# The front of an eight-core attention and FFN kernel: converting weight DMAs, K, V and Q in SBUF, attention of the first token tiles among later projections

## The edit

All weights are now loaded by DMAs on GpSimd's queue that convert f32 to bf16 on the way, so VectorE's casts and the staging buffers are gone; Wq, Wk and the convolution come in slices of one output block, and the convolution's eight slices (1.5 MB of f32 each) are loaded twice. The first stage computes Q of all chunks but the convolution, K and V of the first half only, and leaves them in SBUF (`q1`, `k1`, `v1`). The attention of chunk 0 goes token tile by token tile, two heads at a time; one transposing DMA serves both heads of a pair. The second half of the convolution, of K and of V is placed between the attention steps, by the list `LATER`, and so are the projections of finished tiles. P is no longer divided by its row sum: the reciprocals are spread over the partitions by small matmuls, and the product with V is multiplied by them. What chunk 1 needs is stored to DRAM in six larger DMAs. The first four gate blocks of the FFN take tokens of tiles 0 to 3 first, then those of tiles 4 to 7.

```diff
+XORD = [0, 1, 3, 4, 6, 7, 2, 5, 8] + list(range(9, NT))
+Q_TILES = [[6, 9], [16, 18], [27, 27], [33, 33]]
+C_TILES = [9, 18, 27, 33]
+
+
 def _first_order():
     t = lambda a, b: [("t", i) for i in range(a, b)]
-    q = lambda c: [("q", c, s, ot) for s in range(2) for ot in range(8)]
-    k = lambda c: [("k", c, ot) for ot in range(8)]
-    v = lambda c: [("v", kt, half) for kt in VT[c] for half in range(2)]
-    out = t(0, 9) + q(0)
-    out += [("c", 0, 0)] + t(9, 12) + [("c", 0, 1)] + t(12, 15) + k(0) + t(15, 18) + v(0)
-    for c in (1, 2):
-        n = T0[c] + 9
-        e = [n + 3, n + 6, n + 9] if c == 1 else [n + 2, n + 4, n + 6]
-        out += [("c", c, 0)] + t(n, e[0]) + [("c", c, 1)] + t(e[0], e[1]) + q(c) + k(c) + t(e[1], e[2]) + v(c)
-    return out + [("c", 3, 0), ("c", 3, 1)] + q(3) + k(3) + v(3)
+    q = lambda c, s, a=0, b=8: [("q", c, s, ot) for ot in range(a, b)]
+    out = t(0, 6) + q(0, 0, 0, 2) + t(6, 7) + q(0, 0, 2, 4) + t(7, 8) + q(0, 0, 4, 6) + t(8, 9) + q(0, 0, 6, 8)
+    out += q(0, 1) + t(9, 12) + [("c", 0, 0)] + t(12, 15) + [("c", 0, 1)] + t(15, 18) + [("c", 0, 2)]
+    out += q(1, 0) + [("c", 1, 0)] + q(1, 1, 0, 4) + [("c", 1, 1)] + q(1, 1, 4, 8) + [("c", 1, 2)]
+    n = 18
+    for ot in range(3, 8):
+        out += [("c", 0, ot)] + t(n, n + 1) + [("c", 1, ot)] + t(n + 1, n + 2)
+        n += 2
+    for ot in range(8):
+        out += [("k", 0, ot), ("k", 1, ot)]
+        if n < NT:
+            out += t(n, n + 1)
+            n += 1
+    out += q(2, 0) + q(2, 1)
+    out += [("v", kt, half) for kt in range(6) for half in range(2)]
+    return out + q(3, 0) + q(3, 1)
...
+WOS = [62, 70, 78, 86, 94, 104, 120, 136]
+STEPS = 150
+FILL_W = [1.1, 0.95, 0.95, 0.8, 0.65, 0.5, 0.35, 0.0]
+
+
+def _later_order():
+
+    cost = {("c", 2): 1.3, ("c", 3): 0.8, ("k", 2): 1.3, ("k", 3): 0.86, ("v", 0): 1.73}
+    work = [("c", c, ot, w) for ot in range(8) for c in (2, 3) for w in range(3)]
+    work += [("k", c, ot, 0) for c in (2, 3) for ot in range(8)]
+    work += [("v", kt, half, 0) for kt in range(6, 11) for half in range(2)]
+    price = [cost[(it[0], it[1] if it[0] != "v" else 0)] for it in work]
+    total, share, n, spent = sum(price), 0.0, 0, 0.0
+    out = []
+    for s in range(STEPS):
+        if s < 128:
+            share += FILL_W[s // 16] / (16 * sum(FILL_W)) * total
+        due = [("r", s // 16 - 1, half) for half in range(2)] if s % 16 == 3 and 19 <= s <= 131 else []
+        due += [("w", WOS.index(s), half) for half in range(2)] if s in WOS else []
+        now = []
+        while n < len(work) and (spent + price[n] / 2 <= share or s >= 127):
+            now.append(work[n])
+            spent += price[n]
+            n += 1
+        while due and n and n < len(work) and work[n][0] == "c" and work[n][3] > 0:
+            now.append(work[n])
+            spent += price[n]
+            n += 1
+        out.append(now + due)
+    return out
+
+
+LATER = _later_order()
...
+        wcr = [at(f"wcr{i}", 6144 * i, 3072, BF16) for i in range(3)]
+        wv, wk, wq = at("wv", 18432, 8192, BF16), at("wk", 34816, 8192, BF16), at("wq", 51200, 8192, BF16)
+        xT = [at(f"xT{i}", 67584 + 18432 * i, 8 * XW[i], BF16) for i in range(4)]
+        ktmp_a, ktmp_b = at("ktmp_a", 135168, 8 * 772, BF16), at("ktmp_b", 188480, 8 * 640, BF16)
+        q1, k1, v1 = at("q1", 147520, 8192, BF16), at("k1", 163904, 6144, BF16), at("v1", 176192, 6144, BF16)
+        q2, k2, v2 = at("q2", 81920, 7168, BF16), at("k2", 67584, 5120, BF16), at("v2", 98304, 5120, BF16)
...
         def sync_program(sy):
-            loads = [0]
-
-            def load_weights(upto):
-
-                for p in range(loads[0], upto):
-                    kind, i = LOADS[p]
-                    if p >= 2:
-                        sy.wait_ge(s_cast, p - 1)
-                    src = fw[i] if kind == "f" else aw[i] if kind == "a" else aw[NA + i]
-                    sy.dma_start(stage[p % 2][:, :], src).then_inc(s_stage[p % 2], 16)
-                loads[0] = max(loads[0], upto)
-
             sy.dma_start(cst_sb[:, :], cst).then_inc(s_cst, 16)
-            sy.dma_start(scales[:, :], sc_in).then_inc(s_scl, 16)
-            for kind, i in FIRST_LOADS:
-                if kind == "x":
-                    if i >= 4:
-                        sy.wait_ge(s_lb, i - 3)
-                    sy.dma_start(lx[i % 4][:, :], x_kv[i * 128:(i + 1) * 128, :]).then_inc(s_lx[i % 4], 16)
-                else:
-                    load_weights(i + 1)
-            load_weights(NA + 2)
-
-            def load_kvq(ch, hp):
-
+            for t in range(NT):
+                if t >= 4:
+                    sy.wait_ge(s_lb, t - 3)
+                sy.dma_start(lx[t % 4][:, :], x_kv[XORD[t] * 128:(XORD[t] + 1) * 128, :]).then_inc(s_lx[t % 4], 16)
+                if t == 5:
+                    sy.dma_start(scales[:, :], sc_in).then_inc(s_scl, 16)
+
+            def transpose_pair(P):
+                j, hp = divmod(P, 8)
+                sy.wait_ge(s_exp1, 2 * P + 2)
+                if P >= 5:
+                    sy.wait_ge(s_pv1, P - 4)
+                elif P == 0:
+                    sy.wait_ge(s_pg, v_in)
+                    sy.wait_ge(s_zero, 1)
+                w2 = 2 * wid(j)
+                sy.dma_start(pt1[P % 5][:, 0:w2].rearrange("p (k q) -> p k q", q=128), p1[P % 3][:, 0:w2],
+                             transpose=True).then_inc(s_pt1[P % 5], 16)
...
+            for s in range(STEPS):
+                if s >= 2 and s % 2 == 0 and s <= 128:
+                    transpose_pair(s // 2 - 1)
+                if s == CONV:
+                    sy.wait_ge(s_pg, out_of[("c", 3, 7)])
+                    load_bo(bo1)
+                    for r in range(3):
+                        load_xres(0, r)
+                for r in range(8):
+                    if s == WOS[r] + 12:
+                        transpose_x2(r)
+                        if r + 3 < 8:
+                            load_xres(0, r + 3)
+                if s == 134:
+                    sy.wait_ge(s_pv1, 64)
+                    for q in (s_q2st, s_qtst, s_k1st, s_v1st, s_k2st, s_v2st):
+                        sy.wait_ge(q, 16)
+                    for hp in range(2):
+                        load_kvq(hp)
...
+            g.wait_ge(s_lx[3], 16)
+            for ot in range(8):
+                g.dma_start(cut(wq, ot, 1024), wq_d[ot]).then_inc(s_wq[ot], 16)
+
+            def load_slice(n):
+                if n >= 3:
+                    g.wait_ge(s_pg, slice_free(n - 3))
+                g.dma_start(wcr[n % 3][:, :], wc_d[n % 8]).then_inc(s_wc[n % 3], 16)
+
+            def load_wk(a, b):
+                for ot in range(a, b):
+                    g.dma_start(cut(wk, ot, 1024), wk_d[ot]).then_inc(s_wk[ot], 16)
+
+            def load_wv(a, b):
+                for i in range(a, b):
+                    g.dma_start(cut(wv, i, 2048), wv_d[i]).then_inc(s_wv, 16)
+
+            by_head = lambda dram, c0, c1: dram[:, :, c0:c1].rearrange("h p c -> p h c")
+            for n in range(5):
+                load_slice(n)
+            load_wk(0, 4)
+            load_slice(5)
+            load_wk(4, 8)
+            load_slice(6)
+            load_wv(0, 2)
+            load_slice(7)
+            load_wv(2, 4)
+            g.wait_ge(s_pev, group[("q", 1, 1, 7)] + 1)
+            g.dma_start(by_head(q_d, 1024, 1152), view(qt, 128)).then_inc(s_qtst, 16)
+            for n in range(8, 11):
+                load_slice(n)
+            g.wait_ge(s_pev, group[("k", 1, 7)] + 1)
+            g.dma_start(by_head(k_d, 0, 768), view(k1, 768)).then_inc(s_k1st, 16)
+            g.wait_ge(s_pev, group[("v", 5, 1)] + 1)
+            g.dma_start(by_head(v_d, 0, 768), view(v1, 768)).then_inc(s_v1st, 16)
+            g.wait_ge(s_pev, NG)
+            g.dma_start(by_head(q_d, 1152, 2048), view(q2, 896)).then_inc(s_q2st, 16)
...
+            def load_unit(u):
+                k = (u - 16) % 3
+                if u >= 19:
+                    g.wait_ge(s_mm, mm_unit(u - 3))
+                for i in range(2):
+                    g.dma_start(cut(ring[k], i, 2048), fw[2 * u + i]).then_inc(s_hw[k], 16)
...
-            def cast(p):
-
-                kind, i = LOADS[p]
-                if kind == "a" and i < NA:
-                    dst = [wq, wcv[0], wcv[1], wcv[2], wk, wv][i // 4][:, (i % 4) * 2048:(i % 4 + 1) * 2048]
-                elif kind == "a":
-                    if i == NA:
-                        v.wait_ge(s_pg, NG)
...
-                v.wait_ge(s_stage[p % 2], 16 * (p // 2 + 1))
-                v.tensor_copy(dst, stage[p % 2][:, :]).then_inc(s_cast, 1)
...
+            def row_max1(i):
+                w = wid(i // 16)
+                v.wait_ge(s_s1, i + 1)
+                if i >= 8:
+                    v.wait_ge(s_exp1, i - 7)
+                src = pf[4 + i % 4] if i < 96 else psw[i % 2]
```

(259 more changed lines are left out.)

690 lines of the change are left out of this document (336 added, 354 removed).

## What the kernel has to compute

```python
kc = conv1d(x, Wconv, window 3, stride 3)      # x: (4, 4096, 1024), f32
k_tmp = concat([x[:, :1], kc], axis=1)         # 1366 rows
q, k, v = x @ Wq.T, k_tmp @ Wk.T, k_tmp @ Wv.T # 16 heads of 64
scores = q @ k.T / 8 + mask * -1e9             # query q sees key i if 3 i < q + 0.001
attn = softmax(scores) @ v @ Wo.T + bo

x = x + layernorm(attn(layernorm(x)))
# FFN of x2 = layernorm(x), hidden width 4096
h = silu(x2 @ w1.T * w1_s) * (x2 @ w2.T * w2_s)
h = gelu(h @ h1.T * h1_s)
h = gelu(h @ h2.T * h2_s)
x = x + layernorm(h @ w3.T * w3_s)
```

## Baseline

| | before |
|---|---|
| median of three runs | 3241.03 us |
| profiled execution: its own time | 3244.32 us |
| profiled execution: span of the slowest core | 3242.7 us |
| TensorE busy | 2990.1 us, 92% |
| VectorE busy | 1298.2 us, 40% |
| ScalarE busy | 1127.1 us, 35% |
| DMA moved | 454.67 MB, mean 140 GB/s |
| granted TensorE clock, mean of the core | 0.946 or 0.945 on all cores |

### One profiled run, no edit

How to read it: one execution, slowest core, us unless ns; L and a number is a source line. 1 busy time by engine, 2 the same in 40 slices (tenths; PEclk the granted TensorE clock), 3 DMA queues, 4 the chain that set the end, 5 groups by cost and what they waited for, 6 DMA issues and landing times.

```text
span 3242.7 us, 42390 instructions; the slowest of 8 cores (3229.0 to 3242.7 us)
## 1 busy us (share of the span) xinstructions
PE 2990.1 (92%) x15003; PEld 1413.2 (44%) x15256; DVE 1298.2 (40%) x1960; ACT 1127.1 (35%) x1674; POOL 278.7 (9%) x379
## 2 busy tenths in 40 slices
PE   4799666569999999999999999999999999999997
PEld 3457322224444444444444444444444444444443
DVE  4520355555553333333333332233444446444322
ACT  2333334236665555555554342032111111111102
POOL 1122100110000000000000111021000100000002
PEclk9899655689999999999999999999999999999999
DMA  8731455545656656566556657555354554455473
GB/s 274 239 97 52 115 120 129 143 144 161 175 164 178 180 163 175 162 175 180 166 165 183 231 194 196 136 118 123 54 96 78 89 94 78 79 94 88 78 144 96
DMA packets 308349, 454.67 MB, mean 140 GB/s; under 512 B 232816, under 2 KB 235760, under 8 KB 281520
## 3 DMA queue, kind: packets, MB, share of 16 engines
q1 hardware_dynamic: 272528, 330.82, 36.0%
q0 software_dynamic: 35616, 121.13, 19.8%
HBM read 456.59 MB, written 33.03 MB: 151 GB/s over the span
## 4 chain that ended last, share of the span: by engine, by line
PE 83%; DMA 8%; DVE 4%; issue 2%; SPq 1%; ACT 1%; DVEq 0%; POOL 0%; POOLq 0%; ACTq 0%
PE pf L1226 27%; PE pf L1249 21%; PE pf L1207 13%; PE pf L1308 6%; PE pg L1081 3%; DMA pta<-pa 3%; PE po_b L1154 2%; DMA stage<-aw 2%; PE ps_b L1138 2%; PE pf L1169 2%; DMA wt<-fw 1%; PE pg L1118 1%; PE pg L1102 1%; PE pg L1112 1%; SPq L342 1%
## 5 line engine op out<-in xcount | busy, mean ns | idle before, releaser
L1249 PE MATMUL pf<-asum,wt 128*128 128x512 bf16 x2508 | 560.1, 381 | 11.6 <-DMA wt<-fw 3.5
L1226 PE MATMUL pf<-hsl,ring 128*128 128x512 bf16 x1993 | 447.9, 379 | 2.8
L1226 PE MATMUL pf<-csl,ring 128*128 128x512 bf16 x2000 | 445.7, 379 | 2.5
L1249 PEld LDWEIGHTS pf<-asum,wt 128*128 128x128 bf16 x2560 | 250.2, 98 | 316.4 <-issue 21.6
L1226 PEld LDWEIGHTS pf<-csl,ring 128*128 128x128 bf16 x2048 | 199.2, 98 | 233.6
L1226 PEld LDWEIGHTS pf<-hsl,ring 128*128 128x128 bf16 x2048 | 198.4, 98 | 226.7
L616 DVE TENSOR_REDUCE att<-ps_b 128x1 f32<-128x1024 f32 (+5 forms) x128 | 167.1, 1306 | 321.2 <-PE ps_b L1140 321.2
L561 DVE CAST ring<-stage 128x2048 bf16<-128x2048 f32 x176 | 214.6, 1220 | 120.1 <-DMA stage<-fw 56.0
L745 DVE TENSOR_TENSOR wt<-wt,wt 128x2048 bf16<-128x2048 bf16 x160 | 195.2, 1221 | 120.7 <-DMA wt<-fw 73.9
L1001 ACT ACT_TABLE_LOAD x113 | 145.0, 1283 | 272.2 <-PE pf L1226 269.5
L1207 PE MATMUL pf<-x2T,ring 128*128 128x512 bf16 x997 | 225.8, 381 | 13.6 <-DMA x2T<-x2a 11.8
(11 more groups left out here) (131 smaller groups left out, 2991.6 us busy)
## 6 DMA issues: line engine op xcount, KB each, us to landing
stage<-fw SPq DMA_DIRECT2D x176, 1024.0 KB, 5.0
wt<-fw POOLq DMA_DIRECT2D x176, 512.0 KB, 7.3
stage<-aw SPq DMA_DIRECT2D x32, 1024.0 KB, 8.5
lx<-x_kv SPq DMA_DIRECT2D x33, 512.0 KB, 7.8
qb<-q_d SPq DMA_DIRECT2D x16, 256.0 KB, 7.2
o_d<-oT POOLq DMA_DIRECT2D x16, 256.0 KB, 5.5
xresa<-x_own SPq DMA_DIRECT2D x8, 512.0 KB, 4.5
xp_d<-xresa POOLq DMA_DIRECT2D x8, 512.0 KB, 3.4
```

Source lines behind the costliest of these rows:

```text
L1226: ins = t.matmul(pf[2 * (m % 2) + th][:, :], cut(wu, k, 128), src[:, k * 1024 + th * 512:k * 1024 + th * 512 + 512], start=(k == 0), stop= ...
L1249: ins = t.matmul(bank[:, :], cut(w, k, 128), rhs, start=(first and k == 0), stop=(k == 15), skip_group_check=not first)
```

## On the chip

Faster: a run takes 3.6% less time than it did.

The kernel takes 3127.47 us after the change (median of four runs, 3123.46 to 3148.21) and 3241.98 us before it; the ratio is 0.964, 95% interval 0.9572 to 0.9708. It is faster by 3.6%, and the time lies 12 us above the forecast range.

The account below looks back on a forecast made before the run. TensorE was taken to bound the kernel: 400 us of front work plus 20, 30, 30 and 20 us starts the FFN at about 500 instead of 692 us; 3241 - 192 = about 3050 us, range 3005 to 3115 us (8 in 10).

Parts of the forecast that it names:

- a front of 500 us instead of 692: Part before the FFN: 400 us of TensorE work plus waits and tail, so the FFN begins at about 500 us.
- the rest at its old length: FFN part behind the front: 2551 us at full clock, TensorE busy for 2511 us, hardly shortened by the change.
- Where the time was to come from: Front: TensorE often waits there, and attention shows 160.4 us of its work at a granted clock of 0.50.
- The first stage: Start of the front: about 46 MB needed, 165 us at 278 GB/s, only just fed; should end near 220 us.
- Attention and tail: Front behind the first stage: attention with its filler about 250 us; 20 us from last exponential to first gate.
- 30 us for the widest tiles: Attention in the front: 30 us added for the two-bank steps of the widest tiles.
- hardly shortens the rest: FFN part, 2551 us: VectorE's casts vanish there, but TensorE sets that pace, so little time is gained.
- The other side: Attention clock stays 0.50, 210 us become 420, loads 60 us late; front near 720, time about 3270 us; slower 0.02.
- 50 us of waits: Attention and tail: 30 us for two-bank steps of the widest tiles and 20 us of tail.

## Review

### Why the prediction was right in direction and wrong in size

The prediction had 3050 us, and 3005 to 3115 us as its range: a front of 500 us instead of 692, and behind it the rest at its old length.

**The main cause of the outcome.** The change made the kernel faster by 115 us (3242 to 3127 us) because the time up to the first FFN matmul fell by 140.5 us (676.2 to 535.7 us), while the gate stage behind it became 24.3 us longer. Of the 140.5 us, 61.5 us went away when three parts were undone together. Each alone cost: the second half of the convolution, K and V among the attention steps, 24 us when done ahead of them; VectorE's division between the exponential and the transpose, 28 us when put back; one transposing DMA for two heads, 6 us when split into two, within the noise. The other 78 us belong to what was left: K, V and Q kept in SBUF, converting loads in place of VectorE's casts, the order by token tile with two heads together, and the projections of finished tiles among the steps. With the three parts undone the tail from the last row maximum to the first gate matmul took 25 us instead of 88, what comes ahead of the attention steps ended 29 us earlier, and the steps took 14 us more. Of the parts that were left only the place of the output projections was tried, and in the kernel after it is worth nothing by itself: with all eight behind the attention the tail grew by 37 us, the steps shrank by about as much, and the kernel took 3128 us. So it is known in which stages the 78 us lie, and it stays open which edit made them.

**Where the time was to come from** was right: TensorE waited in the front, the change filled these waits and raised the granted clock in the attention from 0.50 to 0.94 and 0.72, and TensorE's busy time up to the first FFN stretch fell from 479 to 416 us.

**The first stage.** Its terms (190 us of work, 20 us until the first tiles, 30 us of waits for weights) make 240 us, and it took 241 us. The "near 220 us" that the text also gave does not follow from its own terms.

**Attention and tail: the mis-sized terms.** The prediction gave 260 us (210 us of TensorE work at full clock, 30 us for the widest tiles, 20 us of tail); it was 308 us, of which 37 us were tail. TensorE was busy for 226.6 us instead of 210 us, and it stood for 81 us instead of 50 us. The clock was not full throughout, as the 210 us had it: it was 0.72 and 0.68 behind 400 us, where the filler is thin. How much of the 48 us that makes was not measured. (The 210 us hold 85 us for the attention's own matmuls; 160.4 us at a clock of 0.50 are 80 us at full clock.) In 38 of the 81 us it waited for transposes, the longest time 14 us. Thinning the bulk loads that run beside them did not help (3136 us, longest transpose 24.3 us), so what delays those transposes was not found.

**The FFN part: the step that failed.** The prediction said that the change "hardly shortens the rest", since TensorE sets that pace, and entered it with its old length, 2551 us; it took 2577 us. TensorE paces that part only as long as the transposed P of the second chunk's attention, which runs beside it, comes in time: before the change it landed after 3.4 us in the gate stage, the first 273 us of the FFN, and TensorE never waited for it. A gate block takes about 8 us. The new fetches of the gate weights wait for the end of a gate block, which is when the transpose of P is issued too: it then lands after 7 to 9 us, and six more tiles are fetched in three bursts near the stage's end. TensorE waited 22 us for transposed P there, and the stage took 24.3 us longer. Fetching each tile one gate later cut TensorE's waits for P in 560 to 710 us from 9.8 to 3.7 us and raised those in the next 100 us from 13.4 to 18.0 us, as means of eight cores (stage 294 us; two cores gained 18 us, three lost 6 to 7 us); spreading the bursts alone did the reverse (10.9 and 10.1 us, stage 295 us); both together, with the spread begun three gate tiles earlier, left 1.3 us of these waits and gave 269.7 us and 3112 us, which lies just inside the forecast range, though its interval reaches beyond. In the mean the two faults hide one another: removing one lets the other take back the gain. By the Trainium skill, "DMA: Bandwidth & Descriptors", section "Issuing engines are not separate DMA queues", DMAs of the sync and gpsimd engines run on the same 16 DMA engines and interleave; the trace agrees, as the transposes on one queue landed after 7 us instead of 3.4 us when the fetches on the other began with them.

**The other side**, a front that stays at half clock and ends at 720 us, did not come: with the filler done ahead of the attention its clock was 0.58 and 0.67, and the time still only 3153 us. Its own terms did not add up either: 210 us more of TensorE work and 60 us of late loads on top of 500 us are 770 us, unless they fill the 50 us of waits.

Added up: the terms of attention and tail were short by 48 us, the FFN part by 26 us, and the first stage by 1 us. That is the 75 us between the forecast's sum (500 and 2551, 3051 us) and the 3126 us of the profile. The time missed the range by 12 us, and each of the two large shortfalls is more than that.

### What to carry to other kernels

A stage that TensorE fills to 99% is not untouched when its loads move to another queue or another trigger: look at what else that trigger releases, and at how long the small latency-bound DMAs (here the transposes) may take before TensorE stands. When two faults share one budget of time, an edit that removes one may show no gain; read the stretches of the stage separately before dropping the theory. Work placed among the steps of a loop hides only as far as the loop really waits: here interleaving saved 24 us for 88 us of filler, and for the output projections nothing.

### What the runs showed of the hardware

- The transposes of P in the second chunk's attention (768 to 1408 columns) landed after 3.4 us in the median, and after 7.0 us when a converting fetch of a 128x2048 f32 tile had been issued 0.5 us before it. With fetches in bursts the longest took 16.4 us, and 18.5 us with the tiles fetched later. With the fetch moved by one gate, about 3.5 us, and the prefetch spread the median was 4.8 and 3.7 us in the two stretches. All of this is core 5.
- A DMA transpose held SyncE's queue for 1.19 us in the median before the change (one head, 128 to 768 columns, 128 of them in the attention of chunk 0), and for 1.23 us after it with two heads in one (64 of them). The queue waited for P for only 51 of 255 us before, and for 203 of 308 us after.
